# Moving the scatters, the barrier and the column totals around the passage into the expert pass

### Which function is being tuned?

```python
x = _L0_conv_ref(x, ...)                      # (32, 56, 56, 64): 7x7 windows, 4 heads, convs, ffn, layernorm
t = _to_tokens(x)                             # reshape alone
t = t + _L1_attn_ref(_ln_t(t), ...)           # h = tanh(xp + h @ W_hh.T), from a zero state
t = t + _L1_ffn_ref(_ln_t(t), ...)
# _L1_ffn_ref, per token:
logits = xt @ Wr + br
top_p, top_idx = jax.lax.top_k(softmax(logits), 2)
weights = top_p / top_p.sum(axis=-1, keepdims=True)
h = gelu(einsum('end,edh->enh', layernorm(xt) * ln_g + ln_b, W1) + b1)
y = einsum('enh,ehd->end', h, W2) + b2
out = (weights[:, :, None] * y_of_the_two).sum(axis=1)
```

### What does the change do?

The late scatters go: all 50 of an iteration are issued beside its norms, 25 ahead of the regrouping of the next images and 25 behind it. Behind the loop, GpSimd joins the barrier ahead of its last 50 scatters, and SyncE waits for them only ahead of the first load of scattered rows; the first four blocks' W2 loads and the first block's weight copy go ahead of that. In the last routing the column totals come ahead of the turned rows, which alternate between two PSUM banks.

```diff
-LATE = 28
+LATE = NG
+W2_EARLY = 4
@@ sync
         spread_totals(ITERS)
         sp.wait_ge(v_swapped[0].h, v_swapped[0].upto(ITERS, 8))
-        for c in range(RG):
-            sp.wait_ge(scattered[c].h, scattered[c].upto(ITERS, in_group(c)))
         end_of_phase1(sp)
...
-                if (k + 2 >= 0 or not first) and (k + 2 < 8 or not last):
+                if (k + 2 >= W2_EARLY or not first) and (k + 2 < 8 or not last):
                     load_w2(i, k + 2)
 
+        for k in range(W2_EARLY):
+            load_w2(0, k)
+        for c in range(RG):
+            sp.wait_ge(scattered[c].h, scattered[c].upto(ITERS, in_group(c)))
         m_iteration(0, True, False)
@@ gpsimd
         first_heads(ITERS - 1)
         pool.wait_ge(vh_done.h, vh_done.upto(ITERS, 1))
-        scatter(ITERS - 1, LATE, NG)
         pool.wait_ge(pad_stored.h, pad_stored.upto(ITERS, 1))
+
+        pool.drain().then_inc(phase1_end.h, 1)
         scatter(ITERS, 0, NG)
-        end_of_phase1(pool)
@@ scalar
-        def evacuate_rows(i, c):
+        def evacuate_rows(i, c, turned=1):
...
-                                 bank(1)[held, 0:CH * cols].rearrange("p (n k) -> p n k", k=CH), ACT.Copy
+                                 bank(turned)[held, 0:CH * cols].rearrange("p (n k) -> p n k", k=CH), ACT.Copy
...
         second_gate(ITERS)
+        evacuate_totals(ITERS)
         for c in range(RG):
-            evacuate_rows(ITERS, c)
-        evacuate_totals(ITERS)
+            evacuate_rows(ITERS, c, 1 + 2 * (c % 2))
         end_of_phase1(act)
@@ vector, m_iteration
-                if there(k + 1):
+                if there(k + 1) and (k + 1 or not first):
                     stage_w(i, k + 1, 0)
...
-                if there(k + 1):
+                if there(k + 1) and (k + 1 or not first):
                     stage_w(i, k + 1, 1)
...
+        for side in range(2):
+            stage_w(0, 0, side)
         m_iteration(0, True, False)
@@ tensor
         def turn_rows(i, c, projecting=True):
...
-            pe.wait_ge(trow_done.h, trow_done.upto(i, c))
-            if c == TOT_AT // 4 and projecting:
+            pe.wait_ge(trow_done.h, trow_done.upto(i, c if projecting else c - 1))
+            if c == (TOT_AT // 4 if projecting else 0):
                 pe.wait_ge(totals_done.h, totals_done.upto(i, 1))
...
-                last = nc.tensor.transpose(bank(1)[0:wide, 128 * q:128 * q + 128], t2[:, lo:lo + wide], ident)
+                last = nc.tensor.transpose(bank(1 if projecting else 1 + 2 * (c % 2))[0:wide, 128 * q:128 * q + 128],
+                                           t2[:, lo:lo + wide], ident)
...
-            else:
-                pe.wait_ge(trow_done.h, trow_done.upto(i, RG))
...
-        for c in range(RG):
-            turn_rows(ITERS, c, False)
         for u in range(UNITS + 3):
             route(ITERS, u, False)
+            if u == TOT_AT:
+                turn_rows(ITERS, 0, False)
+        for c in range(1, RG):
+            turn_rows(ITERS, c, False)
         end_of_phase1(pe)
```

### What does the profiler show before the change?

How to read it: one execution, slowest core, us unless ns; L and a number is a source line. 1 busy time by engine, 2 the same in 40 slices (tenths; PEclk the granted TensorE clock), 3 DMA queues, 4 the chain that set the end, 5 groups by cost and what they waited for, 6 DMA issues and landing times. The chain is left out here.

```text
span 4314.1 us, 94193 instructions
## 1 busy us (share of the span) xinstructions
PE 3803.2 (88%) x30788; PEld 2464.3 (57%) x30788; DVE 2790.8 (65%) x7397; ACT 2275.7 (53%) x4310; POOL 2424.1 (56%) x2873
## 2 busy tenths in 40 slices
PE   4999999999999999999999999992499999999996
PEld 3665756657566575665765756651355555555553
DVE  4664756647566475664665746652488888888875
ACT  2454554544545445454454545541376666666664
POOL 3453555535555355454554545545377777777777
PEclk9999999999999999999999999995699999999998
DMA  4110211112111121121211211110222222222221
GB/s 103 30 33 29 59 38 39 40 31 59 37 39 41 33 57 38 36 50 32 49 39 35 58 31 43 39 33 19 54 79 77 76 75 76 77 76 76 74 65 28
DMA packets 491094, 216.05 MB, mean 50 GB/s; under 512 B 364367, under 2 KB 452420, under 8 KB 490614
## 3 DMA queue, kind: packets, MB, share of 16 engines
q1 hardware_dynamic: 434518, 156.84, 15.3%
q0 software_dynamic: 56096, 53.18, 3.8%
HBM read 91.50 MB, written 90.00 MB: 42 GB/s over the span
## 5 line engine op out<-in xcount | busy, mean ns | idle before, releaser
L761 POOL DMA_INDIRECT rows_scratch<-rows,pos_u x857 | 844.8, 986 | 731.9 <-issue 629.4
L823 POOL DMA_INDIRECT out_y<-orow,ids x896 | 934.3, 1043 | 329.6 <-issue 296.3
L1057 ACT ACTIVATE g<-banks,bst 128x512 f32<-128x512 f32 x896 | 566.1, 685 | 161.6 <-PE banks L2000 161.5
L867 ACT ACTIVATE probs<-probs 128x392 f32<-128x392 f32 x512 | 272.9, 536 | 637.5 <-DVE probs L1165 635.2
L729 POOL TENSOR_SCALAR k_heads<-k_sb,const 128x392 f32<-128x392 f32 x516 | 307.4, 609 | 532.2 <-issue 445.5
L2000 PE MATMUL banks<-xs,wst 128*128 128x512 f32 x1792 | 468.2, 403 | 44.4 <-issue 40.1
L1639 PE MATMUL banks<-k_heads,q_diag 128*128 128x196 f32 x2048 | 462.9, 349 | 7.8 <-issue 5.7
L2011 PE MATMUL banks<-g,w2st 128*64 128x512 f32 x1792 | 433.9, 605 | 0.0
L740 POOL TENSOR_SCALAR v_heads<-v_tok,const 128x256 f32<-128x256 f32 x516 | 259.9, 526 | 275.3 <-DVE v_tok L1154 267.9
L2000 PEld LDWEIGHTS banks<-xs,wst 128*128 128x128 f32 x1792 | 320.1, 188 | 139.5 <-issue 76.7
L1670 PE MATMUL banks<-v_heads,probsT 128*64 128x34 f32 x8192 | 338.7, 227 | 6.9 <-ACT probsT L873 5.2
(11 more groups left out here) (247 smaller groups left out, 6961.9 us busy)
## 6 DMA issues: line engine op xcount, KB each, us to landing
v_all<-v_tok SPq DMA_DIRECT2D x1032, 32.0 KB
rl<-rows_scratch SPq DMA_DIRECT2D x224, 136.0 KB
w2st<-in_W2pair SPq DMA_DIRECT2D x224, 128.0 KB
x_in<-in_x SPq DMA_DIRECT2D x272, 98.0 KB
rows_scratch<-pad SPq DMA_DIRECT2D x16, 1632.0 KB, 6.7
out_y<-orow,ids POOLq DMA_INDIRECT x896
rows_scratch<-rows,pos_u POOLq DMA_INDIRECT x857, 2.2
rows_scratch<-pad SPq DMA_DIRECT2D x1, 4352.0 KB, 15.2
```

The source lines that it names most:

```text
L761: nc.gpsimd.indirect_dma_start(rows_dram, bass.IndirectOffsetOnAxis(ap=pos_u[held, col:col + 1], axis=0), rows[held, col, :], None, bounds ...
L823: nc.gpsimd.indirect_dma_start(out_rows, bass.IndirectOffsetOnAxis(ap=ids[:, k % 4, r:r + 1], axis=0), orow[:, k % 4, r, :], None, bounds_ ...
L1057: nc.scalar.activation(g[:, k % 2, j, :], bank(j), ACT.Gelu, bias=bst[:, k % 2, j % 2, j // 2:j // 2 + 1]).then_inc(g_done.h, 1)
```

### How fast was the old version?

| | before |
|---|---|
| time, median of 3 runs (lowest to highest) | 4310.42 us (4305.29 to 4318.52) |
| the profiled execution: time, span | 4315.94 us, 4314.1 us |
| mean granted clock of TensorE | 0.949 |
| busy: TensorE, VectorE, ScalarE, GpSimd | 88%, 65%, 53%, 56% |
| TensorE busy, 2950 to 3000 us | 10.74 of 50 us |
| TensorE busy, 3000 to 3060 us | 0 of 60 us |
| TensorE busy, 3100 to 3180 us | 80 of 80 us |
| row scatter, issue to landing (median) | 2.2 us |

### Faster or slower?

Faster: a run takes 1.2% less time than it did.

| | before | after |
|---|---|---|
| time, median (lowest to highest) | 4308.44 us of 6 runs (4305.29 to 4318.52) | 4259.53 us of 6 runs (4254.52 to 4265.03) |
| the profiled execution: time, span | 4315.94 us, 4314.1 us | 4252.85 us, 4251.0 us |
| mean granted clock of TensorE | 0.949 | 0.953 |

The ratio is 0.9884, with a 95% interval of 0.987 to 0.9898: the kernel is about 49 us faster.

What follows compares the result with a forecast made beforehand. TensorE paces the 16-iteration loop, and a serial chain of routing, 50 scatters, barrier and loads bounds the passage. Shortening that chain by 50 us gives 4310.4 - 50 = 4260 us, 4247 to 4275 in 8 of 10 cases.

Steps and rivals of the forecast that it cites:

- Counts first: Last routing: column totals, ahead of the turned rows, start right behind the one-hot table; everything behind moves up 20 us.
- The late scatters: Last routing: row copies wait for 22 late scatters; moving these into the norms helps the counts bring the 20 us.
- Barrier and preparation: Passage: 32.9 us between last scatter and first row load run beside 50 scatters still taking 64 us; landing and issue remain.
- The loop: Loop: 22 more scatters, 28 us, in POOL's norms start head copies 0.4 us late, still in time; nothing counted.
- The slower side: Loop: later regrouped images or fuller POOL delay norms 3.5 us per iteration, 56 us in all, 4316 us; chance slower 0.02.

### Why was the prediction right?

**The sum.** The prediction was 4260 us, from 20 us of counting and 30 us of barrier and preparation; measured were 4259.5 us. The main cause is the passage from the loop to the second part: counted from the one-hot table (which marks each token's pair of experts) to the first turned block of the second part, it fell from 147.1 to 99.5 us, by 47.6 us of the 49. Two changes shortened it, and each was run alone. With only the barrier part (GpSimd joins the barrier ahead of its last 50 scatters, SyncE waits for them at the first row load, and the early weight loads and weight copy go ahead of it) the kernel took 4282.45 us, 27.1 us less than before. With only the counts part (the column totals ahead of the turned rows, in two PSUM banks) it took 4290.92 us, 18.7 us less. With both, and the 22 late scatters put back beside the attention, it took 4258.77 us, 50.8 us less: the time of the changed kernel.

**Counts first: right.** The step said that the column totals need the one-hot table alone, stand behind row copies that wait for the late scatters, and would start 20 us earlier. With the counts part alone they start 2.16 us behind the one-hot table instead of 22.06, and the first of the last 50 scatters 27.05 us behind it instead of 46.29.

**The late scatters: named beside the counts as a cause of these 20 us, and not needed for them.** Moved beside the norms as the only change, they shorten the passage by 12.8 us (4295.28 us), since the row copies no longer wait for landings; put back into the changed kernel, they cost 0.7 us of the passage and nothing that the times show. They and the counts open the same wait, so their gains don't add up: against the one-hot table the first of the last 50 scatters starts 13.0 and 19.2 us earlier with each alone and 19.7 us with both.

**Barrier and preparation: right in mechanism, two terms of it mis-sized.** The step said that the 32.9 us of barrier, weights, folding and tables vanish beside 50 scatters that still take 64 us. What remains from the start of the last scatter to the row load is 2.23 us, not the 3.6 us of the sum (0.9 of scatter, 2.2 of landing, 0.5 of issue): 1.4 us better. The 2.2 us are the profile's median from issue to landing; the sum put them behind the scatter's end, and the measured 2.23 us from its start suggest that they hold the 0.9 us already. The 50 scatters grew, however, from 62.50 to 66.30 us between the starts of the first and the last: 3.8 us worse. That term was read from a stretch in which VectorE was idle. In the changed kernel VectorE folds the weights in three operations of 2.29, 1.23 and 2.29 us, and two scatters beside them took 2.85 and 2.75 us instead of 0.97. With these operations cut into eight each, the longest scatter was 1.16 us and the run 63.27 us. The expert weights' loads go on in both, so they are not what stretches it. The two errors partly cancel: 50.4 us were counted for the passage and 47.6 came. That the total was met to 0.5 us is luck on top of a right mechanism: the passage fell short by 2.8 us, the sum started from a before of 4310.4 us where six runs gave 4308.4, and 1.3 us of the measured gain lie outside the passage and are traced to nothing.

By the Trainium skill ("SBUF — State Buffer", section "🔬 SBUF: two separate sides"), a DMA issued by GpSimd cannot get its descriptors written while VectorE runs an operation in a 2-port mode, since the two share a port pair. The same page of the Trainium skill (section "A bandwidth-pool intuition that's wrong (but worth ruling out)") has such a DMA blocked until VectorE's end plus about 115 ns. For the first of the two long scatters the trace agrees: it ends at 2970.25, 0.12 us behind the end of the fp32 cast at 2970.13. With the barrier part alone it is 0.13 us, and with the late scatters put back 0.12 us. That scatter had begun under the multiplication ahead of the cast, at 2967.40, so it was held over two operations. The second long scatter ends 0.85 us behind the end of the wide subtraction (2972.46) and 0.21 us behind that of the narrow cast after it (2973.10). The subtraction held it in any case, since a scatter of 0.97 us begun at 2970.56 would have ended before the narrow cast began at 2972.49. Whether the narrow cast held it further the trace doesn't tell: 0.85 us is nearly the whole 0.97 us of a scatter, as it would be if it was held near its own start until the subtraction ended. No run varies the mode in which VectorE works, so the port as the reason is the page's; the runs show that long operations of VectorE hold scatters and short ones hardly do.

**The loop: predicted to stay, and it did as far as runs can tell.** The step said that GpSimd (POOL) would start the head copies (the keys of the next attention, spread by head) 0.4 us late, inside the 2.3 us that lay between their end and TensorE's reading of them. In the iteration looked at, the keys (k_sb) were ready at 1841.05 and the copies began at 1842.32, 1.27 us later (0.29 us before the change), and TensorE took them up 1.33 us behind their end. The lateness was thus about 1 us and not 0.4, and still hidden. So it was in the other iterations of this profile: the copies began 0.49 to 1.78 us behind k_sb, and TensorE's load came 4.9 us behind k_sb each time, as before the change. In the attention POOL is now idle for 2.3 to 3.8 us ahead of the later k_heads copies (POOL TENSOR_SCALAR k_heads), where it had 0.24 us. A line of POOL's timeline and a stretch of the attention (busy us and instructions of PE, PEld, DVE, ACT and POOL, TensorE's clock, DMA share, GB/s), first of before, then of after:

```profile
1871.69 2.62 POOL L729 TENSOR_SCALAR k_heads<-k_sb,const 128x392 f32<-128x392 f32 x4 [0.24 <-DMA rows_scratch<-rows,pos_u]
```

```profile
1871.00:1882.00 11.00, 10.66 (x117) 8.81 (x114) 9.06 (x23) 6.10 (x12) 8.62 (x13) 1.00 0.44 106
```

```profile
1872.92 2.31 POOL L732 TENSOR_SCALAR k_heads<-k_sb,const 128x392 f32<-128x392 f32 x4 [3.44 <-issue]
```

```profile
1865.00:1876.00 11.00, 10.66 (x117) 8.84 (x116) 8.85 (x22) 6.37 (x13) 4.17 (x8) 1.00 0.35 70
```

POOL's busy time falls from 8.62 to 4.17 us of 11, and TensorE's, 10.66 us, doesn't move. The 12 us by which the loop ended earlier in the one profile are not the change's: a kernel with the unchanged loop ended it 12.65 us earlier than the kernel before did. The slower side, 3.5 us an iteration for the regrouped images 14 us later, did not come about: the last 14 iterations, from one regrouping of images to the next, take together 2484.9 us with the change. In four kernels with the old split of the scatters they take 2492.4 us (the kernel before), 2484.2 us (barrier part alone), 2488.4 us (counts part alone) and 2485.4 us (late scatters put back), so neither a loss nor a gain stands out of the spread.

**What stays open.** The last part, the 224 blocks, took 1232.0 us in the profile before and 1228.7 us in that after. No run isolates these 3.3 us; in the profiles of the five other kernels that were run the same blocks took 1223.4 to 1232.3 us. The barrier part and the counts part were each run as a whole, so what the early weight loads, the early weight copy or the second PSUM bank bring by themselves is not shown.

### What carries over to other kernels?

Where an engine's last batch of work closes a phase, ask what the next phase's preparation truly reads: here only the first row load needed the scatters, and a barrier behind them that also held up loads, folding and tables cost 27 us. Two changes that open the same wait can be worth little more than the larger of them (here 13.0 us and 19.2 us alone, 19.7 us together); time each alone and one without the other before you keep both. The time at which a profile reaches the end of a long loop differed by 12 us between two kernels with one and the same loop, so measure a passage from a mark at its own start.

### What did the runs show of the hardware?

- An indirect DMA on GpSimd that takes 0.97 us took 2.85 and 2.75 us (3.42 and 2.74 us with the barrier part alone, 2.98 and 2.74 us with the late scatters put back) beside VectorE operations of 2.29, 1.23 and 2.29 us with 128x2048 fp32 elements, and at most 1.16 us beside the same work in pieces of 128x256.
- After 50 scatters the way over GpSimd's drain and the barrier took 9.1 us, from the last scatter's end at 3044.73 to the first load of W1 at 3053.83, and 9.1 us again in the two other kernels that keep this barrier; the way over the scatters' own semaphores took 1.3 us, from 3016.65 to 3017.97. Which part of the 9.1 us is the drain wasn't tried.
- The granted clock of TensorE lies at 0.50, the lower of its two levels (1.2 of 2.4 GHz), from 3000 to 3018 us, where TensorE has done nothing since 2966 us, and is 0.65 on average from 3018 to 3040 us as the blocks begin. Before the change it was 0.50 up to 3080 us as well, and 0.77 from 3080 to 3100.
